# A second wait of VectorE on its own one-hot, between the two halves of a piece

## What was changed

Between the two one-hots of a piece DVE now waits until the first is done. A semaphore of its own counts the first ones; the second still counts the piece for PE and for DVE's own next piece.

```diff
         onehot_ready = sem("onehot_ready")
+        first_chunk_ready = sem("first_chunk_ready")
...
                     for e in range(PIECE_CHUNKS):
                         c = k * PIECE_CHUNKS + e
+                        if e:
+
+                            dve.wait_ge(first_chunk_ready, n * PIECES + g + 1)
                         done = dve.tensor_scalar(onehot[:, g % RING, e].rearrange("p t b -> p (t b)"), both,
                                                  row_number[0:HOT_ROWS, c:c + 1], None, ALU.is_equal)
+                        if e == 0:
+                            done.then_inc(first_chunk_ready, 1)
                     done.then_inc(onehot_ready, 1)
```

## The program it belongs to

```
e = stack([tbl_0[ids[:, 0]], ..., tbl_25[ids[:, 25]]], axis=1)     # 2048 x 26 x 128
combined = concatenate([dense[:, None, :], e], axis=1)             # 2048 x 27 x 128
z = einsum('bfd,bgd->bfg', combined, combined)[:, upper triangle]  # 2048 x 351
h = concatenate([dense, z, dense], axis=1)                         # 2048 x 607
h = maximum(h @ W_top1 + b_top1, 0)                                # 512
h = maximum(h @ W_top2 + b_top2, 0)                                # 256
y = h @ W_top3
```

## Baseline

| | before |
|---|---|
| median of 3 runs | 380.59 us (378.32 to 380.66) |
| profiled execution | 378.4 us, its span 376.6 us |
| PE matmul busy | 330.5 us, 88% |
| DVE busy | 264.3 us, 70% |
| ScalarE busy | 146.5 us, 39% |
| GpSimd busy | 262.3 us, 70% |
| one-hots (L423) | 320, mean 505 ns, busy 148.2 us |
| PE in the chain that ended last | 79% |
| DVE in the chain that ended last | 3% |

### One profiled run, no edit

The page is one execution under the profiler, slowest core; times in us unless marked ns, Lnnn a source line. Parts: engine busy times, 40 slices in busy tenths (PEclk is TensorE's granted clock), DMA queues, the critical chain, the costliest instruction groups (busy, mean ns, idle before and its releaser), DMA issues.

```text
span 376.6 us, 14460 instructions
## 1 busy us (share of the span) xinstructions
PE 330.5 (88%) x6288; PEld 317.3 (84%) x6288; DVE 264.3 (70%) x581; ACT 146.5 (39%) x310; POOL 262.3 (70%) x263
## 2 busy tenths in 40 slices
PE   0568758899898999999999999999999999997685
PEld 0558658799788999899889998999889989996584
DVE  1799787568667678668768786867766877772434
ACT  2324842433325344432345342535344234433322
POOL 6778777775677757777777777777777777777000
PEclk9998896999989999999999999999999999999888
DMA  6999632132213222143213232413223321111000
GB/s 184 272 257 271 211 106 67 52 134 97 54 52 118 73 91 63 49 136 109 63 49 132 62 102 60 131 50 104 65 58 128 104 63 50 49 55 51 17 3 1
DMA packets 14639, 35.72 MB, mean 95 GB/s; under 512 B 5567, under 2 KB 6719, under 8 KB 14614
## 3 DMA queue, kind: packets, MB, share of 16 engines
q0 software_dynamic: 8192, 16.79, 16.3%
q1 hardware_dynamic: 6422, 18.57, 16.2%
HBM read 35.33 MB, written 0.01 MB: 94 GB/s over the span
## 4 chain that ended last, share of the span: by engine, by line
PE 79%; DMA 7%; issue 6%; ACT 4%; DVE 3%; SPq 1%; DVEq 0%; ACTq 0%
PE ps L541 37%; PE ps L591 14%; PE ps L576 7%; DMA x_cols<-tbl_dram 7%; PE ps L548 6%; PE ps L553 6%; PE ps L549 6%; PE ps L625 2%; DVE onehot L423 1%; ACT x_cols L309 1%; ACT x_cols L314 1%; PE ps L671 1%; DVE hot_lo L396 1%; ACT hot_hi L375 1%; DVE gram_or_hidden L479 0%
## 5 line engine op out<-in xcount | busy, mean ns | idle before, releaser
L252 POOL DMA_INDIRECT cold_rows<-tbl_dram,index x256 | 261.5, 1021 | 86.4 <-issue 76.5
L541 PE MATMUL ps<-onehot,hot_hi 125*128 125x256 f32 x640 | 166.1, 296 | 21.4 <-DVE onehot L423 18.5
L541 PE MATMUL ps<-onehot,hot_lo 125*128 125x256 f32 x640 | 162.0, 290 | 0.0
L423 DVE TENSOR_SCALAR onehot<-hot_index,row_number 125x512 fp32r<-125x512 int32 x320 | 148.2, 505 | 11.9 <-PE ps L541 5.7
L541 PEld LDWEIGHTS ps<-onehot,hot_hi 125*128 125x128 f32 x640 | 127.1, 199 | 23.0 <-issue 14.3
L541 PEld LDWEIGHTS ps<-onehot,hot_lo 125*128 125x128 f32 x640 | 127.3, 199 | 0.0
L591 PE MATMUL ps<-x_cols 128*26 128x26 f32 x4096 | 54.5, 193 | 20.1 <-issue 13.0
L591 PEld LDWEIGHTS ps<-x_cols 128*26 128x26 f32 x4096 | 45.1, 104 | 30.1 <-issue 25.6
L309 ACT ACTIVATE x_cols<-ps 128x512 f32<-128x512 f32 x40 | 49.0, 1243 | 36.6 <-PE ps L541 36.6
L314 ACT ACTIVATE x_cols<-ps 128x512 f32<-128x512 f32 x32 | 37.3, 1266 | 48.0 <-PE ps L576 48.0
L440 DVE STREAM_TRANSPOSE gram_or_hidden<-ps 128x832 f32<-128x832 f32 x16 | 16.8, 1050 | 42.0 <-PE ps L591 42.0
(11 more groups left out here) (49 smaller groups left out, 281.3 us busy)
## 6 DMA issues: line engine op xcount, KB each, us to landing
hot_index<-hot_ids_dram SPq DMA_DIRECT2D x7, 768.0 KB, 4.6
hot_index<-hot_ids_dram SPq DMA_DIRECT2D x9, 512.0 KB, 4.0
x_cols<-tbl_dram SPq DMA_DIRECT2D x10, 448.0 KB
cold_rows<-tbl_dram,index POOLq DMA_INDIRECT x256, 2.5
dense_rows<-dense_dram SPq DMA_DIRECT2D x8, 128.0 KB
gram_or_hidden<-w_pairs_dram SPq DMA_DIRECT2D x1, 702.0 KB
x_cols<-tbl_dram SPq DMA_DIRECT2D x10, 52.0 KB
pairs_or_weighed<-w_dram SPq DMA_DIRECT2D x1, 512.0 KB, 15.4
```

The lines of the kernel that those rows point to most:

```text
L252: pool.indirect_dma_start(cold_rows[:, h, slot, :], None, tables[COLD[slot]], bass.IndirectOffsetOnAxis(ap=index[:, i, at:at + 1], axis=0) ...
L423: done = dve.tensor_scalar(onehot[:, g % RING, e].rearrange("p t b -> p (t b)"), both, row_number[0:HOT_ROWS, c:c + 1], None, ALU.is_equal)
L541: done = pe.matmul(o, part[:, 2 * a + t, c, :], onehot[:, g % RING, e, t, :], start=c == 0 and part is hot_hi, stop=c == HOT_CHUNKS - 1 an ...
```

## Measured

The kernel now needs 1.1% more time.

With the second wait the kernel took 383.62 us (median of 4 runs, 383.17 to 384.28), beside 379.76 us for the kernel before (median of 4 runs, 378.32 to 380.66): a ratio of 1.0107, 95% interval 1.0065 to 1.0148. That is slower by 3.9 us.

The account below looks back on a forecast made before the run. TensorE was taken to bound the steady part, VectorE only the stretch before the first interaction. Added were 1.0 to 1.7 us for eight early pieces and up to 1 us for supertiles with less slack: 382.2 us, range 379.5 to 386.

Parts of the forecast that it names:

- TensorE sets the time in the loop and absorbs the longer one-hots: Steady part: TensorE runs matmuls almost without a gap, VectorE is busy 70% of the span; most added VectorE time is absorbed.
- the cost lies ahead of the first interaction: Before the first interaction: only there does VectorE set the time, its one-hots lying on the chain that ended last.
- a piece would grow by 0.12 to 0.21 us: Each of 160 pieces: 0.12 us of lost overlap, up to 0.21 with the hand-over; 19 to 34 us of VectorE time.
- the overlap that is lost and a hand-over: Between a piece's two one-hots: about 0.12 us of overlap removed, and a second hand-over of 0.09 us, as seen between pieces.
- eight pieces lie on the path: Before the first interaction: four pieces from 32.92 and four from 47.98, each 0.12 to 0.21 us longer, 1.0 to 1.7 us.
- The term for the early pieces: The eight pieces on the path before the first interaction, put at 1.0 to 1.7 us.
- The allowance for the loop: Steady part: up to 1 us for supertiles where the slack is less.
- Slower by over 1%: Whole kernel: chance 0.20, beside 0.76 for within 1% and 0.04 for faster by over 1%.

## Looking back

### Why the prediction was right in its direction and low in its size

The main cause: ahead of the first interaction, PE's first multiplication of the vectors with each other, VectorE makes 24 pieces of one-hots, and once the tables come in time it is itself the bottleneck there. With the wait a piece takes 1.25 us from start to start instead of 1.01, and the first interaction comes 3.9 us later (48.87 us after VectorE's first split of a table, 44.99 before); 3.5 us of this lie behind the start of the fifth piece (37.51 us, 34.01 before), and the rest is a table that VectorE waited for and that came later in that execution. The whole kernel is 3.9 us slower. With the wait in these 24 pieces alone the kernel took 384.27 us beside 379.35, ratio 1.0111 (1.0039 to 1.0183), and the first interaction was 3.5 us later; with the wait in the other 136 pieces alone it took 378.68 us, ratio 1.0012 (0.9968 to 1.0057).

- **That TensorE sets the time in the loop and absorbs the longer one-hots: right.** Two supertiles' first bank stores (VectorE's copies out of PSUM) stand 40.54 us apart after and 40.63 before, though VectorE's idle time ahead of the store fell from 0.76 to about 0.35 us.
- **That the cost lies ahead of the first interaction: right.** The run with the wait in the 24 early pieces has the whole loss, and the run with it in the other 136 shows none.
- **That a piece would grow by 0.12 to 0.21 us: somewhat low where it counts.** Ahead of the first interaction four pieces went from between 3.95 and 4.03 us to between 4.89 and 5.01, 0.24 us a piece. In the loop five pieces went from 4.89 us (at 238.83 before) to 5.88 (at 244.82 after), 0.20 a piece, as forecast. The forecast added the overlap that is lost and a hand-over; what it lacked is that the second one-hot itself takes longer behind a real wait, 0.62 us where it was 0.48. It is the held-up start and not the instructions: with the same increments and a wait that was already met, four pieces took 3.99 us and the kernel 379.28 us beside 379.35. The Trainium skill, "VectorE: DVE Perf Modes", section "The DRAIN you can't avoid", says of the flush of the pipeline behind each VectorE operation: "A next op that is not held starts earlier". This trace agrees: without the wait the second one-hot begins at 33.31, while the first, from 32.92, lasts 0.48 us, so 0.09 us before its end.
- **That eight pieces lie on the path, worth 1.0 to 1.7 us: this is the step that failed.** The forecast counted the two groups of pieces at which the chain of the kernel before arrived, four from 32.92 and four from 47.98. That both count was right. Before 32.92 that chain ran over a table's transfer, but the transfer held VectorE up by only 0.30 us (the idle time in front of the split at 31.78). After these 0.30 us the eight pieces ahead of it, from 20.15 on, are on the path too. So 16 pieces count: 16 x 0.24 - 0.30 = 3.5 us, which is what the run with the wait in the 24 early pieces showed at the first interaction. No run has the wait in these 16 alone; that they are the ones follows from this sum and from the other eight, which are free. The 0.30 us are one execution's: the same row has 0.48 us where the wait was met at once and 0.88 where it stood in the other 136 pieces only, so the cost differs by some tenths from execution to execution.
- **The remaining eight early pieces cost next to nothing.** The first four pieces of all are followed by waits of 0.36 and 1.21 us for tables, and the last four of the first supertile by 1.82 us for ScalarE. With the wait in these eight alone the first interaction was 0.3 us later and the kernel took 379.36 us beside 379.35.
- **The predicted 382.2 us was low by 1.4 us, and with luck no lower.** The term for the early pieces accounts for the miss: 1.0 to 1.7 us were put down, and 3.5 to 3.9 us measured. Two things hid part of it. The allowance for the loop, up to 1 us, wasn't needed as far as the period of the loop shows. And counted from the median then known, 380.59 us, it put down a rise of only 1.6 us for one of 3.9; one more run made that median 379.76. Slower by over 1% had been given a chance of 0.20; the ratio of 1.0107 lies there, though its interval begins at 1.0065.

What stays open is the time behind the first interaction. In the profiled executions it was 322.44 us before, 322.84 after, and 325.12 with the wait in the 24 early pieces alone, though nothing there is changed. Most of these 2.7 us lie in the first supertile: from the first interaction to the next supertile's first bank store it took 44.51 us in that run, beside 42.20 before and 41.78 after. TensorE's mean granted clock in the 36 us from the first interaction on was 0.86 of full speed in that run, 0.91 before and 0.88 after. The run with the wait in eight early pieces alone, whose first interaction came on time, shows the same: 43.84 us at 0.86. So the later start does not explain it: the whole change started latest and took the shortest time of the four. Why two executions had the lower clock no run shows, and there is one trace of each.

### What to carry to other kernels

A step on the chain that ended last says nothing of how close the second chain was: at each step where two chains meet, read how long the waiting engine was idle, since a cost larger than that idle time pulls everything before the meeting point onto the path. Here 0.30 us of idleness stood in front of eight more pieces. The wait between two independent short operations of one engine took away their overlap here, and what that cost was decided by the stretch where the engine has no cushion, not by its share of busy time over the span: of 160 pieces, 144 cost nothing that shows, 136 from the first supertile on and eight ahead of it.

### What the runs showed of the hardware that was not expected

Without a wait two one-hots of 125 x 512 took 0.89 us together. With the second waiting for the first's end, the first took 0.50 us in the chain, the hand-over 0.02 us and the second 0.63 us, 1.15 us in all. Of the 0.26 us lost only 0.02 is shown as hand-over. The rest is about 0.09 us of overlap that is gone and 0.14 us by which the second one-hot's own record is longer (0.62 us at 37.20 after, 0.48 at 33.31 before), so the gaps between the records understate what this wait costs. The Trainium skill, "Perfetto Trace Analysis", section "DVE / Act Engine Instruction (TENSOR_ADD, Activation, etc)", says that the record of such an instruction ends when its writes are acknowledged and that the semaphore's propagation comes after the record. The 0.02 us between the end of the first one-hot and the step of the second agree in kind. Why the second one's record is the longer no run here shows; in the loop of the changed kernel it is not always so (0.49 us at 245.32, 0.51 at 246.44).
